# A recommendation tower: layer 2 with the units of layer 1 stationary, layer 3 as a VectorE pass a tile, bias by single-row matmuls

**Profile.** One profiled execution on the slowest core, in us unless ns is written; L12 is line 12 of the kernel. 1 busy time (PEld: TensorE's weight loads), 2 busy tenths in 40 slices (PEclk: granted clock), 3 DMA queues, 4 the chain that ended last, 5 costly groups with the idle time before them and its releaser, 6 DMA issues.

```text
span 75.1 us, 822 instructions
## 1 busy us (share of the span) xinstructions
PE 62.5 (83%) x248; PEld 29.3 (39%) x251; DVE 44.9 (60%) x85; ACT 35.8 (48%) x71; POOL 38.2 (51%) x44
## 2 busy tenths in 40 slices
PE   3999577859796494599959969979999999999990
PEld 1334222222212031234222324425588857358820
DVE  5679987999999939698869663032704016024020
ACT  0766799959895999991100333113003232233201
POOL 1468686868686868686868686868000000000000
DMA  0799999999999999999611120111100000000000
GB/s 5 206 349 253 397 373 381 374 384 388 367 402 382 369 387 387 359 370 373 222 22 34 23 35 17 35 17 35 17 0 0 0 0 9 0 0 0 1 0 1
DMA packets 5930, 13.10 MB, mean 174 GB/s; under 512 B 1555, under 2 KB 2069, under 8 KB 5926
## 3 DMA queue, kind: packets, MB, share of 16 engines
q1 hardware_dynamic: 4260, 11.52, 42.9%
q0 software_dynamic: 1280, 1.31, 6.7%
q10 hardware_dynamic: 386, 0.21, 0.9%
HBM read 13.04 MB, written 0.00 MB: 174 GB/s over the span
## 4 chain that ended last, share of the span: by engine, by line
PE 47%; DVE 19%; DMA 12%; ACT 10%; SPq 5%; issue 5%; DVEq 0%
PE h_ps L457 24%; DMA tables_sb<-tables 12%; PE look_ps L470 5%; DVE row_sums L568 5%; DVE masked L586 5%; ACT left L312 4%; DVE z L605 4%; SPq L200 4%; PE pair_ps L443 3%; ACT onehot L282 3%; PE pair_ps L470 2%; PE turn_ps L470 2%; PE turn_ps L423 2%; PE look_ps L481 2%; PE look_ps L411 2%
## 5 line engine op out<-in xcount | busy, mean ns | idle before, releaser
L250 POOL DMA_INDIRECT gathered<-large,gid_sb x40 | 38.0, 951 | 14.3 <-issue 11.9
L457 PE MATMUL h_ps<-z,w_sb 128*128 128x512 f32 (+3 forms) x64 | 23.8, 500 | 1.4 <-issue 0.6
L568 DVE TENSOR_REDUCE row_sums<-tables_sb 128x16 f32<-128x1024 f32 (+3 forms) x15 | 18.7, 1256 | 1.0 <-DMA tables_sb<-tables 0.8
L282 ACT ACTIVATE onehot<-h_ps,consts_sb 128x1024 bf16<-128x1024 f32 (+1 forms) x15 | 15.5, 1082 | 2.5 <-PE h_ps L387 1.7
L457 PEld LDWEIGHTS h_ps<-z,w_sb 128*128 128x128 f32 (+2 forms) x64 | 11.3, 190 | 8.9 <-issue 4.8
L605 DVE TENSOR_TENSOR z<-pair_ps,left 128x512 f32<-128x512 f32 (+2 forms) x7 | 4.3, 615 | 14.9 <-ACT left L312 14.9
L369 PE MATMUL h_ps<-zeros 128*128 128x512 bf16 x17 | 6.5, 385 | 2.9 <-ACT onehot L282 2.6
L312 ACT ACTIVATE left<-pair_ps 128x512 f32<-128x512 f32 (+1 forms) x7 | 3.8, 537 | 9.4 <-PE pair_ps L443 9.4
L387 PE MATMUL h_ps<-slot_query,row_w 128*128 128x512 bf16 x28 | 8.2, 379 | 0.0
L369 PE MATMUL turn_ps<-zeros 128*128 128x512 bf16 x18 | 6.2, 525 | 1.2 <-DVE zeros L615 1.2
L286 ACT ACTIVATE mask<-h_ps,consts_sb 128x1024 bf16<-128x1024 f32 x4 | 4.5, 1113 | 1.0 <-PE h_ps L397 1.0
(11 more groups left out here) (53 smaller groups left out, 58.4 us busy)
## 6 DMA issues: line engine op xcount, KB each, us to landing
tables_sb<-tables SPq DMA_DIRECT2D x6, 640.0 KB, 9.5
tables_sb<-tables SPq DMA_DIRECT2D x7, 512.0 KB, 8.4
w_sb<-w SPq DMA_DIRECT2D x6, 256.0 KB, 7.0
gathered<-large,gid_sb POOLq DMA_INDIRECT x40, 2.5
tables_sb<-tables SPq DMA_DIRECT2D x2, 320.0 KB, 9.1
w_sb<-w SPq DMA_DIRECT2D x1, 512.0 KB, 5.8
rid_sb<-row_ids SPq DMA_DIRECT2D x1, 256.0 KB, 3.0
tables_sb<-tables SPq DMA_DIRECT2D x1, 256.0 KB, 9.2
```

Of the source, the lines that this page charges most:

```text
L250: pool.indirect_dma_start(out=gathered[:, t, n, :], out_offset=None, in_=large[n], in_offset=bass.IndirectOffsetOnAxis(ap=gid_sb[:, k:k + ...
L282: nc.scalar.activation(onehot[:, f:f + n, :], h1_ps[:, bank:bank + n, :], ACT.Relu, bias=consts_sb[:, F_ROW_BIAS:F_ROW_BIAS + 1]).then_inc ...
L457: last = nc.tensor.matmul(h1_ps[:, m, at:at + w], w1_sb[0:rows, c, m * P:(m + 1) * P], z[0:rows, c, at:at + w], start=(c == 0), stop=(c == ...
L568: step(nc.vector.tensor_reduce(row_sums[:, f0:f1, 0:blocks], tables_sb[:, a:b, :].rearrange("p (f c) d -> p f c d", c=blocks), op=ALU.add, ...
```

**Starting point.**

| what | us |
|---|---|
| median of 3 runs | 77.86 |
| lowest and highest run | 77.1, 78.39 |
| profiled execution, its own time | 76.94 |
| its span in the trace | 75.1 |
| PE busy in the span | 62.5 (83%) |
| DVE busy | 44.9 (60%) |
| ACT busy | 35.8 (48%) |
| POOL busy | 38.2 (51%) |

**Computes.**

```python
e = stack([tbl_f[ids[:, f]] for f in range(39)], axis=1)   # 512 x 39 x 64
s = sum(e, axis=-1)
z = s[:, ROW] * s[:, COL]                                   # 512 x 741
h = concatenate([z, dense_ctx], axis=1)                     # 512 x 757
h = maximum(h @ W_top1 + b_top1, 0.0)                       # 512 x 512
h = maximum(h @ W_top2 + b_top2, 0.0)                       # 512 x 256
y = h @ W_top3                                              # 512 x 1
```

**Modification.** In layer 2 the units of layer 1 for a tile of 128 rows of the batch are now the stationary operand and all 256 columns of W2 move, so the result has the batch along the partitions. The bias of layer 2 is put into PSUM by a matmul of one row of ones against the bias row, ahead of the tile. Layer 3 is one VectorE instruction a tile: the maximum with 0, the product with W3 (loaded as 128 equal rows) and the sum along the row. One of four filler products before `layer1(6)` goes. The batch is permuted on the way in so that the 128 x 4 result is stored by one DMA in the order of the output. Some of the unchanged or merely declarative lines are left out.

```diff
         w1_sb = sb("w1_sb", [P, CHUNKS, HIDDEN1], fp32)
         w2_sb = sb("w2_sb", [P, HIDDEN1 // P, HIDDEN2], fp32)
         h1 = sb("h1", [P, HIDDEN1 // P, BATCH], fp32)
-        h2 = sb("h2", [P, HIDDEN2 // P, BATCH], fp32)
+        w3_sb = sb("w3_sb", [P, HIDDEN2], fp32)
+        bias2_sb = sb("bias2_sb", [1, HIDDEN2 + P], fp32)
+        weighted = sb("weighted", [P, TILES, HIDDEN2], fp32)
         warm = sb("warm", [P, 1], fp32)
-        y = sb("y", [1, BATCH], fp32)
+        y = sb("y", [P, TILES], fp32)
 
 
...
         def look(g):
             return look_ps[:, :] if g % 2 == 0 else pair_ps[:, 1, :]
 
-        def h2_ps(h, m):
-            return look_ps[:, m * HALF:(m + 1) * HALF] if h == 0 else turn_ps[:, 0:HALF] if m == 0 else pair_ps[:, 0, 0:HALF]
-
-        def y_ps(h):
-            return look_ps[0:1, h * HALF:(h + 1) * HALF]
+        def h2_ps(t):
+            return turn_ps[:, 0:HIDDEN2] if t == 3 else look_ps[:, t % 2 * HIDDEN2:(t % 2 + 1) * HIDDEN2]
 
         block = ctx.enter_context(nc.Block())
...
-                sp.wait_ge(y_ready, h + 1)
-                sp.dma_start(out.rearrange("b a -> a b")[:, h * HALF:(h + 1) * HALF], y[:, h * HALF:(h + 1) * HALF])\
-                  .then_inc(out_stored, 16)
-            sp.wait_ge(out_stored, 32)
+            load(w3_sb[:, :], w3, w3_loaded)
+            sp.wait_ge(y_ready, TILES)
+            sp.dma_start(out.rearrange("(p t) a -> p (t a)", t=TILES), y[:, :]).then_inc(out_stored, 16)
+            sp.wait_ge(out_stored, 16)
 
         @block.gpsimd
...
@@ -351,15 +340,10 @@
             relu1(0, 2)
             copy_large_sums(4)
             copy_left(5)
-            relu2(0, 0)
-            relu2(0, 1)
             copy_large_sums(5)
             copy_left(6)
             relu1(1, 0)
             relu1(1, 2)
-            copy_y(0)
-            relu2(1, 0)
-            copy_y(1)
 
         @block.tensor
...
@@ -462,25 +446,23 @@
                         between(i)
                         i += 1
 
-            def layer2(h, m):
-                cols = slice(h * HALF, (h + 1) * HALF)
+            def add_bias2(t):
+                if t == 0:
+                    pe.wait_ge(bias2_loaded, 16)
+                    pe.wait_ge(masked_ready, GROUPS)
+                elif t == 2:
+                    pe.wait_ge(y_ready, 2)
+                elif t == 3:
+                    pe.wait_ge(sums_t_ready, STAGES)
+                nc.tensor.matmul(h2_ps(t), bias2_sb[:, HIDDEN2:], bias2_sb[:, 0:HIDDEN2], start=(t != 1), stop=False,
+                                 skip_group_check=True)
+
+            def layer2(t):
                 for k in range(HIDDEN1 // P):
-                    if m == 0:
-                        pe.wait_ge(h1_ready[h][k], 1)
-                    last = nc.tensor.matmul(h2_ps(h, m), w2_sb[:, k, m * P:(m + 1) * P], h1[:, k, cols],
-                                            start=(k == 0), stop=(k == HIDDEN1 // P - 1), skip_group_check=True)
-                last.then_inc(layer2_done[h], 1)
-
-            def layer3(h):
-                if h == 0:
-                    pe.wait_ge(h2_ready[h][1], 1)
-                else:
-                    pe.wait_ge(y_ready, 1)
-                for k in range(HIDDEN2 // P):
-                    pe.wait_ge(h2_ready[h][k], 1)
-                    last = nc.tensor.matmul(y_ps(h), consts_sb[:, F_W3 + k:F_W3 + k + 1], h2[:, k, h * HALF:(h + 1) * HALF],
-                                            start=(k == 0), stop=(k == HIDDEN2 // P - 1), skip_group_check=True)
-                last.then_inc(layer3_done, 1)
+                    pe.wait_ge(h1_ready[t // 2][k], 1)
+                    last = nc.tensor.matmul(h2_ps(t), h1[:, k, t * P:(t + 1) * P], w2_sb[:, k, :], start=False,
+                                            stop=(k == HIDDEN1 // P - 1), skip_group_check=True)
+                last.then_inc(layer2_done, 1)
 
             pe.wait_ge(zeros_set, 1)
...
@@ -521,19 +503,21 @@
             layer1(3, lambda i: i == 0 and select(4))
             layer1(4)
             pe.wait_ge(w2_loaded, 16)
-            layer2(0, 0)
+            add_bias2(0)
+            add_bias2(1)
+            layer2(0)
             place(2)
-            layer2(0, 1)
+            layer2(1)
             select(5)
             add_zeros(4)
             layer1(5, lambda i: i == 2 and place(3))
-            layer3(0)
             select(6)
-            add_zeros(4)
+            add_zeros(3)
+            add_bias2(2)
+            add_bias2(3)
             layer1(6)
-            layer2(1, 0)
-            layer2(1, 1)
-            layer3(1)
+            layer2(2)
+            layer2(3)
 
         @block.vector
...
@@ -611,6 +595,14 @@
                 cols = slice(h * HALF, (h + 1) * HALF)
                 dve.wait_ge(layer1_done[h], m + 1)
                 nc.vector.tensor_scalar(h1[:, m, cols], h1_ps[:, m, cols], 0.0, None, ALU.max).then_inc(h1_ready[h][m], 1)
+
+            def layer3(t):
+
+                if t == 0:
+                    dve.wait_ge(w3_loaded, 16)
+                dve.wait_ge(layer2_done, max(2, t + 1))
+                nc.vector.scalar_tensor_tensor(weighted[:, t, :], h2_ps(t), 0.0, w3_sb[:, :], ALU.max, ALU.mult,
+                                               accum_out=y[:, t:t + 1]).then_inc(y_ready, 1)
 
             nc.vector.memset(zeros[:, :], 0.0).then_inc(zeros_set, 1)
...
@@ -670,12 +662,13 @@
             relu1(0, 3)
             multiply_pairs(5)
             sum_large(3)
+            layer3(0)
+            layer3(1)
             multiply_pairs(6)
             relu1(1, 1)
             relu1(1, 3)
-            dve.wait_ge(layer2_done[1], 2)
-            nc.vector.tensor_scalar(h2[:, 1, HALF:], h2_ps(1, 1), consts_sb[:, F_B2 + 1:F_B2 + 2], 0.0, ALU.add, ALU.max)\
-              .then_inc(h2_ready[1][1], 1)
+            layer3(2)
+            layer3(3)
 
 
...
@@ -687,7 +680,9 @@
     for f in range(NUM_FIELDS):
         assert -(-a[f"tbl_{f}"].shape[0] // P) == BLOCKS[f]
 
-    ids = a["ids"]
+
+    order = np.arange(BATCH).reshape(P, TILES).T.reshape(-1)
+    ids = a["ids"][order]
     gather_ids = ids.reshape(TILES, P, NUM_FIELDS).transpose(1, 0, 2)[:, :, LARGE].reshape(P, -1)
 
...
                 selectors[PLACE[pair[side]]:PLACE[pair[side]] + SPLIT, 2 * c + side, r] = 1
     w1[CHUNK_PAIRS[0]:CHUNK_ROWS[0] - 1, 0] = a["W_top1"][len(number):]
     w1[CHUNK_ROWS[0] - 1, 0] = a["b_top1"]
-    dense_t = np.concatenate([a["dense_ctx"].T, np.ones((1, BATCH), np.float32)])
+    dense_t = np.concatenate([a["dense_ctx"][order].T, np.ones((1, BATCH), np.float32)])
     w2 = a["W_top2"].reshape(HIDDEN1 // P, P, HIDDEN2).transpose(1, 0, 2)
+    w3 = np.broadcast_to(a["W_top3"].T, (P, HIDDEN2))
+    bias2 = np.concatenate([a["b_top2"], np.ones(P, np.float32)])[None]
 
 
```

More of the change, by code:

```diff
@@ L74 @@
 MASKS_BY = [UNITS.index(("blocks", g // 2)) + 1 for g in range(GROUPS)]
-F_ROW_BIAS, F_BLOCK_BIAS, F_STEP, F_BSTEP, F_DELTA, F_B2, F_W3, F_INT, F_SLOT = 0, 1, 2, 3, 4, 12, 14, 16, 18
+F_ROW_BIAS, F_BLOCK_BIAS, F_STEP, F_BSTEP, F_DELTA, F_INT, F_SLOT = 0, 1, 2, 3, 4, 12, 14
 F_ALL = F_SLOT + 4
@@ L82, with build @@
 B_ALL = B_IDENT + P
-def build(nc, gather_ids, row_ids, block_ids, tables, large, consts, coef, block_w, bconsts, selectors, w1, w2, dense_t,
-          out):
+def build(nc, gather_ids, row_ids, block_ids, tables, large, consts, coef, block_w, bconsts, selectors, w1, w2, w3, bias2,
+          dense_t, out):
     fp32, bf16, i32 = mybir.dt.float32, mybir.dt.bfloat16, mybir.dt.int32
@@ L152, in build @@
         w2_loaded = sem("w2_loaded")
+        w3_loaded = sem("w3_loaded")
+        bias2_loaded = sem("bias2_loaded")
         dense_loaded = sem("dense_loaded")
@@ L176, in build @@
         h1_ready = [[sem(f"h1_ready_{h}_{m}") for m in range(4)] for h in range(2)]
-        layer2_done = [sem(f"layer2_done_{h}") for h in range(2)]
-        h2_ready = [[sem(f"h2_ready_{h}_{m}") for m in range(2)] for h in range(2)]
-        layer3_done = sem("layer3_done")
+        layer2_done = sem("layer2_done")
         y_ready = sem("y_ready")
@@ L238, in _ @@
                 load_w1(c)
+            load(bias2_sb[:, :], bias2, bias2_loaded)
             load(w2_sb[:, :, :], w2, w2_loaded)
-            for h in range(2):
-                sp.wait_ge(y_ready, h + 1)
-                sp.dma_start(out.rearrange("b a -> a b")[:, h * HALF:(h + 1) * HALF], y[:, h * HALF:(h + 1) * HALF])\
-                  .then_inc(out_stored, 16)
-            sp.wait_ge(out_stored, 32)
+            load(w3_sb[:, :], w3, w3_loaded)
+            sp.wait_ge(y_ready, TILES)
+            sp.dma_start(out.rearrange("(p t) a -> p (t a)", t=TILES), y[:, :]).then_inc(out_stored, 16)
+            sp.wait_ge(out_stored, 16)
         @block.gpsimd
@@ L318, in relu1 @@
                 nc.scalar.activation(h1[:, m, cols], h1_ps[:, m, cols], ACT.Relu).then_inc(h1_ready[h][m], 1)
-            def relu2(h, m):
-                cols = slice(h * HALF, (h + 1) * HALF)
```

(33 more changed lines are left out.)

**Predicted.** The prediction took TensorE's order and the tail behind it to bound the last 18 us. Its terms, -0.1 + 0.6 - 1.0 + 0.2 = -0.3 us, gave 77.5 us, range 76.7 to 78.5 us.

**Outcome.** New time over old: 1.0156, so slower.

The changed kernel took 78.69 us in the median of 20 runs (77.91 to 81.03), beside 78.38 us (76.53 to 79.45) of the kernel before on the same chip. The ratio is 1.0156, with a 95% interval of [1.0114, 1.0198]: slower by 1.6%, some 1.2 us, where 77.5 us had been forecast. The profiled execution took 78.22 us with a span of 76.4 us, beside 75.1 us of before. Some executions have a granted clock of 0.978 in the mean and take longer; ratios leave them out (only the first ratio of the scattered store alone has two of them among its four), and three traces are of such executions, so that only their last 20 us are read: those of the first run of the scattered store alone, of the changed kernel run again, and of the padded bias tensor.

The account below looks back on a forecast made before the run.

Parts of the forecast that it names:

- 0.2 us for the scattered store: Tail: storing 128 pieces of 16 bytes instead of one row adds 0.2 us; a small 128-partition load landed in 2.0 us.
- 0.43 us for each bias product, by its columns: TensorE, layer 2: four added single-row bias matmuls, each a quarter of a 1.73 us block; two delay the first layer 2 by 0.86 us.
- 0.1 us earlier: Last selection, after layer 3 of the first half (0.95 us) leaves TensorE: falls at 65.2 instead of 65.32.
- Turning layer 2: TensorE, layer 2: work stays equal, eight 256-column records taking 1.73 us a block, two tiles still 3.47 us.
- The VectorE passes of the first two tiles: VectorE, tiles 0 and 1: passes should end near 65.4, ahead of the last product.
- The way between layer 2 and the store: Tail: 1.56 us to 73.60 becomes one 128x256 PSUM pass, about 0.5 us with its sum; 1.0 us won.
- The rival named ahead: Slower case: near 1 us per VectorE pass, middle two delaying the last product, store 0.5 us more; about 79.5 us; slower's chance 0.11.

**Why the prediction was wrong.**

**The main cause of the measured outcome is the store**, 128 pieces of 16 bytes whose landing, as the tensors lay in device memory, came 1.0 us later than that of the same pieces in another layout (the landing is the time from the issue until the store's semaphore reports it done). The forecast was 0.3 us faster, 77.5 us; measured was 1.6% slower, a span of 76.4 us in place of 75.1. In both traces the store is issued at 73.6 us. From there to the end of the span it is 1.5 us with the row store of the kernel before and 2.8 us with the 128 pieces of 16 bytes. With the store of the changed kernel turned back into one row, the ratio to the kernel before was 1.0000 [0.9947, 1.0054] and the span 75.2 us.

**The step that failed most: 0.2 us for the scattered store.** It was sized from a load of 11 KB that landed in 2.0 us, beside 1.5 us from the last issue to the end, as a price of the pieces alone. For a scattered store as such it was nearly right: put alone into the kernel before, it made the time from issue to end 1.8 in place of 1.5 us and the ratio 1.0058 [1.0026, 1.0091] (a first run of it gave 1.0164 [1.0072, 1.0256], with the same 1.8 us in its trace; what else made those executions longer is not shown). In the changed kernel it cost 1.3 us. The other 1.0 us came from the layout of device memory: with every instruction kept, and only the small bias tensor padded from 1.5 KB to 192 KB there, the store landed in 1.4 us in place of 2.4, and the ratio to the kernel before fell from 1.0156 [1.0114, 1.0198] to 1.0036 [1.0001, 1.0071]. Small pieces and this layout are both needed for the 2.8 us from issue to end: 16 pieces of 128 bytes took 1.7 us with the tensor of 1.5 KB in place, and the single row 1.6. Why 16-byte pieces are slow in that layout is open. It may be the address at which the output comes to lie; no run moved the output alone, and the traces don't give addresses.

All packets were moved between 74.4 and 74.7 us while the landing came at 76.0: 1.3 us pass behind the last packet. The long landing agrees with what the Trainium skill says (DMA: Bandwidth & Descriptors, "Latency and other measured facts"), that the round trip to the target memory is the largest part of a transfer's fixed cost. The short landing does not fit it, as with the padded tensor the packets were moved by 76.05 us and the store landed at 76.35 (74.95 + 1.4), only some 0.3 us behind them. The same page ("Specifications") says that transfers under 512 bytes are done by read-modify-write; the runs show that this by itself does not bring the long landing, as stores of 144 packets under 512 bytes landed in 1.4 us in three other kernels.

**The second step that failed: 0.43 us for each bias product, by its columns.** The columns did cost that: inside a group the records kept their pace. But next to each change between single-row and 128-row operands TensorE lost 0.19 to 0.20 us, four times: 1.06 in place of 0.86 us for the first two bias products, 1.92 in place of 1.73 us for the layer 2 product group behind them, and the same twice ahead of the last chunk of layer 1. With bias operands of 128 rows, 127 of them zeros, these four groups shrank and no other did, and the way from the first bias product to the store's issue from 16.14 to 15.38 us. A hint stood in the trace of the kernel before: its four layer 3 records of 256 columns, with a stationary operand of one column, took 0.95 us where half a block of layer 2, four records too, takes 0.86. So the first layer 2 came 1.25 us later than before in net instead of 0.86, the last selection 0.3 us later in place of 0.1 us earlier, and the end of layer 2 1.05 us later in place of 0.5 (1.10 with the 0.05 us that the execution was late already). The Trainium skill (TensorEngine Tiling, "Key Properties") says that changing the tiling mode drains TensorE; if one row of operands is run as the 32-row mode, which no run here shows, the trace agrees: weight loads stood still for 0.33 and 0.42 us on entering the shape and 0.33 us on leaving it, and with 128 rows they did not.

**What was right.** Turning layer 2 left its blocks at 1.73 us each. The VectorE passes of the first two tiles ended at 65.4 us, as forecast, and did not hold the last product. The way between layer 2 and the store shrank from 1.59 us (72.04 to 73.63; the forecast put its end at 73.60 and so 1.56) to 0.48 (73.14 to 73.62), a gain of 1.11 us where 1.0 was forecast: 0.42 us for the pass and 0.08 for reading its sum, where a relu, a product of TensorE, a copy and their hand-overs had been.

**The sum as measured:** 1.10 us later at the end of layer 2, 1.11 us less behind it, 1.3 us more from the store's issue to the end: 1.3 us, where -0.1 + 0.6 - 1.0 + 0.2 had been forecast (-0.3 from 77.86 is 77.56; it was put as 77.5). With the bias tensor padded, and so without the long landing, the kernel took 1.0036 of the kernel before, near level; with bias operands of 128 rows, and so without the shape changes as well, it took 0.9945 [0.9888, 1.0001], about the gain that was forecast, though the interval reaches level.

**The rival named ahead** was a pass of 1 us on VectorE that holds back the last product, and 0.5 us for the store. The first part did not happen: the passes took 0.42 us. The second was too small, as the store took 1.3 us more. Neither the forecast nor the rival had the layout of device memory or the change of shape.

**What to carry to other kernels.**

Price the last store of a kernel by what follows its packets, since nothing hides it: a turn of the output that saves an engine's step may give it back in small pieces, and the time from its issue to the end should be compared under more than one layout of device memory before it is put down to the pieces. A product of a single row is not priced by its columns alone where its neighbours have 128 rows; zero-padded operands of the neighbours' shape took 0.76 us less for the same result. Filler products are worth another look when work is put beside them: here the product of VectorE was ready at 66.92 us and TensorE came to it at 67.75, after 0.65 us of fillers and 1.05 us of bias products behind the last selection (66.04). The bias products alone would have filled that wait, so the fillers may cost up to 0.65 us; this is an estimate from these times, as no run left them out. When one experiment gives more than both theories allow, the surplus is a finding: here it led from the bias operands to the layout of memory.

**What the runs showed of the hardware that was not expected.**

- A change between 1-row and 128-row fp32 operands costs TensorE 0.19 to 0.20 us each way, with the weight loads idle for 0.33 to 0.42 us, and both go when the single row is padded to 128.
- The same 144-packet store from the same instructions landed in 2.4 us or in 1.4 us (one trace each, 2.3 where the first was repeated), by whether a tensor that it doesn't touch took 1.5 KB or 192 KB of device memory.
- A VectorE pass of 128x256 fp32 from PSUM with maximum, product and sum took 0.42 us and 0.08 us for the accumulator read, which overlaps its end; without a sum the nearest forms took 0.42 and 0.48 us.
